# Attention stage: the last values of a group moved behind the next group's first scores, gating and variance moved into the next group, the norm moved to GpSimd

### What does this kernel compute?

```python
def _lion_attention(r, k, v, w):          # per head, T = 256 rows of one sequence
    cs = cumsum(w); cs_b = cs - w
    cf = clip(cs - cs[T//2], -60, 60); cb = clip(cs_b - cs_b[T//2], -60, 60)
    A_f = (r * exp(cf)) @ (k * exp(-cf)).T
    A_b = (r * exp(-cb)) @ (k * exp(cb)).T
    return where(i >= j, A_f, A_b) @ v

dxprev = 0.5 * (left(x) + right(x)) - x
xxx = tanh((x + dxprev * maa_x) @ maa_w1)            # five groups of 32
xw, xk, xv, xr, xg = x + dxprev * (maa + xxx_f @ maa_w2_f)
r, k, v, g = xr @ W_r.T, xk @ W_k.T, xv @ W_v.T, silu(xg @ W_g.T)
w = -exp(time_decay + tanh(xw @ dec_w1) @ dec_w2)
y = _lion_attention(r, k, v, w)
y = (y - mean8(y)) * rsqrt(var8(y) + 64e-5) * ln_w + ln_b      # over a head's 8 channels
x1 = layernorm(x + (y * g) @ W_o.T)
top2, weights = top_k(softmax(x1 @ gate_w), 2)       # rows are then sent to their experts
```

### Which lines change?

It reorders the lists of all engines in the first attention stage. The last product with the values of a group (round 7) is issued behind the first scores of the next group. The square, the variance, the deviation, the gating, the projection and the sums of group n-1 go into rounds 0 to 5 of group n. The mix input of a group is computed one group earlier. ScalarE copies y to SBUF before it squares it, so that the bank is free; Ln and Exp of y share one table that is loaded ahead. The deviation and the norm of the rows, and the copy of the normed rows, are done by GpSimd (add, pow, four tensor_scalars, copy). The gating has two VectorE operations in place of three, and the running sums do without the subtraction and the middle copies. Loops on TensorE, ScalarE and SyncE are written out.

```diff
 TensorE, one group
+            def step(n):
+                more = n + 1 < NG
                 for m in range(2 * GT):
...
+                    scores(n, m)
+                    if m:
+                        attend(n, m - 1)
+                    elif n:
+                        attend(n - 1, 2 * GT - 1)
+                    if m == 0:
+                        states(n)
+                    if m == 1 and n:
+                        variance(n - 1)
+                    if more:
+                        if m == 0:
+                            mix_hidden(n + 1)
+                        elif m == 1:
+                            first_factors(n + 1)
+                        elif m == 2:
+                            last_factors(n + 1)
+                        elif m == 3:
+                            decay_and_values(n + 1)
+                        elif m == 4:
+                            decay_logits(n + 1)
+                        elif m == 5:
+                            gate(n + 1)
+                        elif m == 6:
+                            keys(n + 1)
+                        elif m == 7:
+                            turn_keys(n + 1)
+                    if m == 4 and n:
+                        project_out(n - 1)
-                attend(2 * GT - 1)
-                if not last:
-                    turn_keys(n + 1, 1 - b)
-                pe.wait_ge(s_sq, n + 1)
-                mm(X2, C["mean8"], sq[:], start=True, stop=True).then_inc(s_var, 1)
-                if not last:
-                    states(n + 1)

 GpSimd
+            def norm(n):
+                b = n % 2
+                pool.wait_ge(s_z, n + 1)
+                then(nc.gpsimd.tensor_scalar(vr[:], mv[:, :, 1], LN_EPS, None, ALU.add))
+                if n:
+                    pool.wait_ge(s_pick, n)
+                nc.gpsimd.tensor_tensor(rsv[:], vr[:], power[:].broadcast_to([P, GT]), ALU.pow).then_inc(s_lsd, 1)
...
+                for t in range(GT):
+                    i = nc.gpsimd.tensor_scalar(xo[b][0][:, t, 0:P], z[:, t, :], mv[:, t, 0:1], rsv[:, t:t + 1],
+                                                ALU.subtract, ALU.mult)
+                i.then_inc(s_xo, 1)
+                pool.wait_ge(s_xo, n + 1)
+                nc.gpsimd.tensor_copy(xo[b][1][:, :, 0:P], xo[b][0][:, :, 0:P]).then_inc(s_xb, 1)
...
             for n in range(NG):
+                if n >= 2:
+                    scatter(n - 2)
+                if n + 1 < NG:
+                    mask_values(n + 1)
+                if n:
+                    norm(n - 1)

 ScalarE: in round 0 squares(n - 1), in round 1 deviation(n - 1)
+            def squares(n):
+                act.wait_ge(s_y, n + 1)
+                op(ysb[:], Y, ACT.Copy)
+                op(sq[:], Y, ACT.Square).then_inc(s_sq, 1)
+            def deviation(n):
+                nc.scalar.preload_act_table_set("natural_log_exp_and_others")
+                act.wait_ge(s_var, n + 1)
+                op(sd[:], X2, ACT.Ln, bias=eps[:, 0:1]).then_inc(s_lnv, 1)
+                act.wait_ge(s_lnv, n + 1)
+                op(rs[:], sd[:], ACT.Exp, scale=-0.5).then_inc(s_sd, 1)

 VectorE, behind the diagonal of round m
+                    if m == 0:
+                        state_mask(n)
+                        if n >= 2:
+                            choose(n - 2)            # waits for s_lsd of GpSimd
+                    elif m == 1:
+                        if more:
+                            factor(0, n + 1)
+                            factor(1, n + 1)
+                        spread(n, 1)
+                    elif m == 2:
+                        if more:
+                            for f in (2, 3, 4):
+                                factor(f, n + 1)
+                    elif m == 3:
+                        if n:
+                            gated(n - 1)
+                        if n >= 2:
+                            dispatch(n - 2)
+                    elif m == 4:
+                        if more:
+                            running_sums(n + 1)
+                    elif m == 5:
+                        if n:
+                            sums(n - 1)
+                    elif m == 6:
+                        if more:
+                            gate(n + 1)
+                            scale_keys(n + 1)
...
+                    elif m == 7:
+                        if more:
+                            spread(n + 1, 0)
+                            if n + 2 < NG:
+                                mix_input(n + 2)
-                dve.wait_ge(s_sd, n + 1)
-                then(v.tensor_tensor(ya[:], Y, rs[:], ALU.mult))
-                then(v.tensor_scalar(ya[:], ya[:], lnwb[:, 0:1], lnwb[:, 1:2], ALU.mult, ALU.add))
-                v.tensor_tensor(yn[:], ya[:], gs[b][:], ALU.mult).then_inc(s_yn, 1)
-                if not first and not last:
-                    norm(n - 1, 1 - b, r - 1)
```

More of the change, by code:

```diff
@@ L101, in constant_columns @@
     return {k: (a - start, b - start) for k, (a, b) in where.items() if start <= a and b <= end}, slice(start, end)
[L104 to L124, removed]
 def tile_table(v, then, run, C, cnt, over, base, skipped, le, lt, ef, ends, NT, route):
@@ L188, in lion_stage @@
         nb = sb("nb", [P, GTOK])
+        uf = sb("uf", [P, GTOK])
+        ysb = sb("ysb", [P, GTOK])
+        Ec = sb("Ec", [P, GSEQ, SEQ + 1])
+        power = sb("power", [P, 1])
+        vr = sb("vr", [P, GT])
         xin = sb("xin", [P, GTOK])
@@ L283, in lion_stage @@
         s_padr, s_tab, s_pads, s_mw = sem("lion_pad_row"), sem("lion_tile_table"), sem("lion_pads_out"), sem("lion_expert_weights_in")
-        s_dve, s_act = sem("lion_vector_steps"), sem("lion_scalar_steps")
+        s_dve, s_pool = sem("lion_vector_steps"), sem("lion_pool_steps")
         block = ctx.enter_context(nc.Block())
[L288 to L295, removed]
         @block.sync
         def _(sp):
-            one = lambda rows, n: rows[bass.ds(n, 1)].rearrange("g p t c -> (g p) t c")
-            load_x = lambda n, b: sp.dma_start(xp[b][:, :, 1:SEQ + 1],
-                                               xT_rows[bass.ds(n, 1)].rearrange("g p s t -> (g p) s t")).then_inc(s_x[b], 16)
+            one = lambda rows, n: rows[n]
+            load_x = lambda n: sp.dma_start(xp[n % 2][:, :, 1:SEQ + 1], xT_rows[n]).then_inc(s_x[n % 2], 16)
             sp.wait_ge(s_zero, 4)
-            load_x(0, 0)
+            load_x(0)
             loads = [(con[:], consts[:, columns]), (maa[:], w["maa"]), (maa_w1[:], w["maa_w1"]),
@@ L342, in _, with store_rows @@
[L342 to L353, removed]
+            def store_rows(n):
+                sp.wait_ge(s_xo, n + 1)
+                sp.dma_start(o_rows[n], xo[n % 2][0][:, :, 0:P]).then_inc(s_out[n % 2], 16)
@@ new lines, in _ @@
+            spread_values(0)
+            for n in range(NG):
+                if n + 1 < NG:
+                    spread_values(n + 1)
+                if n == 0:
+                    sp.wait_ge(s_xf, NF)
+                    sp.wait_ge(s_xgp, 1)
+                    load_x(2)
+                if n and n + 1 < NG:
+                    sp.wait_ge(s_z, n)
+                    sp.dma_start(xr[(n + 1) % 2][:], x_rows[n + 1]).then_inc(s_xr[(n + 1) % 2], 16)
+                if n + 3 < NG:
+                    sp.wait_ge(s_sc, 8 * n + 7)
+                    load_x(n + 3)
+                if n:
+                    store_rows(n - 1)
+                if n == NG - 3:
@@ L373, in _ @@
             pe.wait_ge(s_zero, NZ)
[L375 to L410, removed]
@@ L412, in turn_keys, with mix_hidden, first_factors @@
-            def turn_keys(k, b):
+            def mix_hidden(k):
+                pe.wait_ge(s_xin, k + 1)
+                mm(X1, maa_w1[:, 0:P], xin[:], start=True, stop=True)
+                mm(X0[0:D_MIX, :], maa_w1[:, P:P + D_MIX], xin[:], start=True, stop=True).then_inc(s_h, 1)
+            def first_factors(k):
+                pe.wait_ge(s_ht, k + 1)
+                for f, bank_f in enumerate((X0, X1)):
+                    rows = slice(D_MIX * f, D_MIX * f + D_MIX)
+                    mm(bank_f, maa_w2[rows, 0, :], hid1[rows, :], start=True, stop=True).then_inc(s_mm, 1)
@@ L451, in _ @@
             spare = lambda t: S4[:, t, 320:320 + NE]
[L453 to L466, removed]
-                            i = mm(Y[32 * g:32 * g + 32, t * P + 32 * q:(t + 1) * P], vx[b][:, 4 * t + q, 32 * g:32 * g + 32],
-                                   at[m % 2][:, g, q % 2, 0:k], start=False, stop=False, skip_group_check=True)
-                        for g in range(4 if q else 0):
-                            i = mm(Y[32 * g:32 * g + 32, t * P:t * P + 32 * q], vx[b][:, 4 * t + q, 32 * g:32 * g + 32],
-                                   at[m % 2][:, g, q % 2, k:P], start=False, stop=(q == 3), skip_group_check=True)
-                    if m == 7:
-                        i.then_inc(s_y, 1)
@@ new lines, in scores @@
+            def scores(n, m):
```

(66 more changed lines are left out.)

501 lines of the change are left out of this document (239 added, 262 removed).

### What did one profiled run look like?

One profiled execution on the slowest core, in us unless ns is written; L12 is line 12 of the kernel. 1 busy time (PEld: TensorE's weight loads), 2 busy tenths in 40 slices (PEclk: granted clock), 3 DMA queues, 4 the chain that ended last, 5 costly groups with the idle time before them and its releaser, 6 DMA issues. The chain is left out here.

```text
span 1455.0 us, 34737 instructions
## 1 busy us (share of the span) xinstructions
PE 971.9 (67%) x12845; PEld 719.9 (49%) x12846; DVE 777.2 (53%) x2285; ACT 584.6 (40%) x1135; POOL 559.8 (38%) x564
## 2 busy tenths in 40 slices
PE   6776877787754999915555485888245665541996
PEld 2554554555543999802232364788013433331885
DVE  3555776667553555517878576111234555442565
ACT  1444444544432555526666522111133433330664
POOL 0111213320343444434535100100246688874676
PEclk9888987888656999956777787765566666555998
DMA  3112221222512222121322214111711111101110
GB/s 92 31 44 52 54 64 39 68 52 57 164 37 61 59 60 57 45 85 44 102 64 67 54 53 59 19 26 18 236 29 37 40 55 43 37 8 41 52 53 27
DMA packets 159861, 83.13 MB, mean 57 GB/s; under 512 B 63731, under 2 KB 149721, under 8 KB 159600
## 3 DMA queue, kind: packets, MB, share of 16 engines
q1 hardware_dynamic: 153072, 68.57, 18.5%
q0 software_dynamic: 6656, 12.70, 2.7%
HBM read 52.66 MB, written 29.61 MB: 57 GB/s over the span
## 5 line engine op out<-in xcount | busy, mean ns | idle before, releaser
L570 POOL TENSOR_TENSOR a_vx<-a_vx,a_con 128x2048 f32<-128x2048 f32 x8 | 36.2, 4524 | 286.3 <-DMA a_vx<-lion_values 286.3
L1065 ACT ACTIVATE bx_h<-bx_up,bx_cur 128x128 f32<-128x128 f32 x288 | 82.1, 368 | 101.7 <-PE bx_up L1036 101.7
L649 ACT ACTIVATE a_at<-a_scores 128x1024 f32<-128x1024 f32 x64 | 65.3, 1020 | 113.8 <-PE a_scores L500 113.6
L994 POOL DMA_INDIRECT chosen_b<-bx_ys,bx_to x72 | 74.5, 1035 | 90.5 <-DVE bx_ys L1108 89.2
L495 PE MATMUL a_scores<-a_rk,a_kx 32*128 32x128 f32 (+3 forms) x1024 | 65.1, 333 | 57.9 <-DVE a_at L841 55.5
L2073 POOL TENSOR_TENSOR g_stt<-g_ssq,g_powers 128x64 f32<-128x64 f32 x8 | 84.9, 10608 | 44.4 <-DVE g_ssq L2261 33.1
L495 PEld LDWEIGHTS a_scores<-a_rk,a_kx 32*128 32x128 f32 x1024 | 49.0, 225 | 84.0 <-DVE a_at L841 69.2
L1036 PE MATMUL bx_up<-bx_xT,bx_cur 128*128 128x128 f32 x576 | 82.8, 288 | 2.1 <-DVE bx_cur L1081 1.1
L562 POOL DMA_INDIRECT regions_b<-a_xo,a_seat x64 | 63.6, 994 | 48.8 <-DVE a_seat L813 27.7
L1018 PE MATMUL bx_down<-bk_w,bx_h 128*128 x576 | 81.7, 285 | 0.4 <-ACT bx_h L1065 0.4
L1036 PEld LDWEIGHTS bx_up<-bx_xT,bx_cur 128*128 128x128 f32 x576 | 71.4, 195 | 10.7 <-issue 3.6
(11 more groups left out here) (414 smaller groups left out, 2729.1 us busy)
## 6 DMA issues: line engine op xcount, KB each, us to landing
a_vx<-lion_values SPq DMA_DIRECT2D x32, 256.0 KB, 4.5
bx_xs<-regions_b SPq DMA_DIRECT2D x72, 65.0 KB, 1.8
bk_w<-in_b_w SPq DMA_DIRECT2D x16, 256.0 KB, 6.2
c_part<-chosen_b SPq DMA_DIRECT2D x16, 256.0 KB, 3.8
g_X<-rows SPq DMA_DIRECT2D x16, 256.0 KB, 3.6
dk_w<-in_d_w SPq DMA_DIRECT2D x16, 256.0 KB, 6.1
dx_xs<-regions_d SPq DMA_DIRECT2D x40, 65.0 KB, 1.8
a_xp<-in_a_xT SPq DMA_DIRECT2D x8, 256.0 KB, 5.2
```

Source lines behind the costliest of these rows:

```text
L570: nc.gpsimd.tensor_tensor(vx[b][:], vx[b][:], C["vhead"].unsqueeze(1).broadcast_to([P, GTOK // 32, P]), ALU.mult).then_inc(s_vx, 1)
L649: op(at[m % 2][:], S4[:, :, 0:320].rearrange("p g (q k) -> p g q k", q=2)[:, :, :, 0:P], ACT.Copy).then_inc(s_ata, 1)
L994: nc.gpsimd.indirect_dma_start(dest, bass.IndirectOffsetOnAxis(ap=to[u][:, 0:1], axis=0), ys[u][:], None, bounds_check=dest.shape[0] - 1, ...
L1065: i = op(h[u % 2][:, f, :], BU[u % 2][:, f * P:(f + 1) * P], act_fn, bias=cur[u % 2][:, FC * P + f:FC * P + f + 1])
```

### How long did it take before?

| | |
|---|---|
| median of 3 runs | 1455.25 us (1450.02 to 1455.26) |
| the profiled execution's own time | 1456.81 us |
| its span | 1455.0 us |
| busy share of the span: TensorE, VectorE, ScalarE, GpSimd | 67%, 53%, 40%, 38% |
| mean granted clock of TensorE | 0.763 |
| first scores copied / last (L649) | 48.9 us / 411.0 us |
| y squared in the first and the last group (L662) | 83.7 us / 414.1 us |

### What was expected?

The boundary between groups was taken as the bound: about 6 us saved on each of seven, 42 us, and perhaps 3 us at the end, give 1455 - 45 = 1410 us, range 1390 to 1437.

### Faster or slower?

Run time went down by 3.0%.

The change makes the kernel faster: a median of 1413.74 us in four runs (1399.48 to 1419.71) against 1455.26 us (1450.02 to 1463.79) for the kernel before beside it, a ratio of 0.9695 (95% interval 0.9604 to 0.9786). Six more runs of the same kernel in a later comparison gave 1410.91 us and 0.9665 (0.9626 to 0.9703).

What follows compares the result with a forecast made beforehand.

Steps and rivals of the forecast that it cites:

- The boundary bounds the group: Between groups, last diagonal to second round's scores takes 13.7 us, a round otherwise 4 to 5; about 6 us saved each.
- 2.5 us of VectorE work less in a group: Per group, VectorE loses norm, subtraction and one gating operation, about 2.5 us; ScalarE gains a copy of about 0.6 us.
- The floor: Per group, TensorE's 36.5 us, less any gain from a clock above 0.86, plus some 3 us small waits: about 39.5.
- The last values behind the first scores: At the boundary, last values, states and mix products fill TensorE during the first copy; its idle there was 6.54 us.
- A group had taken 45.6 us: Before the change, one square of y to the next, 226.55 to 272.16 us, was taken as a group's length.
- 3 us at the end: At the end, a table load and a gating step go, saving perhaps 3 us more.
- The norm and the power on GpSimd cost nothing: GpSimd's power for four columns costs under 1 us, and GpSimd is busy only 13.64 us of 50.
- The rival forecast: Norm behind the mask, which awaits the values' DMA, stalls VectorE's choice, say 8 us, every group: 1465 us; slower 0.06.

### Why was the prediction right, and what it had not seen?

The main cause, as the traces show it: TensorE waits less. Averaged over five groups of a profile, it stood idle 11.1 us of a group before the change and 4.6 after (4.2 in a second profile), while its busy time stayed near 36 us (36.6 before, 35.3 and 36.7 after). Of these 6.5 us, 5.3 were saved at the boundary, where the second round's scores had waited for a diagonal behind Ln, Exp, gating and norm. Another 2.2 were saved between the copies of rounds 5 and 6 (counted from 0), where VectorE had held TensorE up with the dispatch of rows and the running sums in one list; new waits of 1 us between rounds 2 and 5 stand against that.

Edits that put parts back show that the change needs two things. One is the place of the chain from the square of y to the gating. With this chain put back ahead of the next group's first copy, the kernel took 1415.9 us; the same edit put the last values ahead of the first scores, which alone brings the changed kernel from 1410.9 to 1395.7 us, so the chain costs 20 us. The other is VectorE's work spread evenly: with the choice of experts, the dispatch and the running sums put back as they were, the kernel took 1429.6 us, 19 us more than the changed one. With both put back it took 1451.5 us (0.997 of the kernel before), and the gain of some 45 us was gone.

The time came back by another way, though. The kernel with both put back idles 6.7 us a group on TensorE, not 11.1, and is busy 40.2 us, not 36.6, at a lower granted clock (0.77 over 100 to 390 us; before 0.83 over 100 to 400). So these runs show what the changed kernel can't do without. They don't show that the two parts are all that the kernel before lacked.

The size was forecast well. 1410 us were predicted, from a group of 39.5 us; measured were 1413.7 and, repeated, 1410.9 us, from a group of 39.2 us on average (40.0 in the second profile). Point by point:

- *The boundary bounds the group, 6 us are saved on each of seven, and a round otherwise costs 4 to 5 us.* Right in the sum and, in the main, in the cause. The starts of ScalarE's copies of the scores, averaged over five groups of one profile each, give this (us a group; the busy and idle times of TensorE are from windows of the same stretches):

| stretch | before | after | last values first | chain put back, last values first | lists put back | both put back |
|---|---|---|---|---|---|---|
| boundary: last round, round 0 to 1 | 16.72 | 13.02 | 9.85 | 14.37 | 10.96 | 13.39 |
| round 1 to 2 | 7.65 | 4.58 | 4.58 | 3.54 | 6.44 | 6.73 |
| rounds 2 to 7 | 23.35 | 22.27 | 23.40 | 22.76 | 25.66 | 26.68 |
| group | 47.72 | 39.87 | 37.83 | 40.68 | 43.05 | 46.80 |
| TensorE idle at the boundary | 8.64 | 3.37 | 1.96 | 3.62 | 2.32 | 3.22 |
| TensorE idle in the group | 11.09 | 4.62 | 2.83 | 4.52 | 5.16 | 6.65 |
| TensorE busy in the group | 36.63 | 35.25 | 35.00 | 36.16 | 37.89 | 40.15 |
| end of the stage | 454.3 | 398.6 | 385.2 | 404.2 | 424.3 | 448.6 |

  A second profile of the changed kernel gives 13.30, 4.58, 23.02 and 40.90, so differences of 1 us between columns are not to be read. The boundary lost 5.3 us of waiting and got only 3.7 us shorter, because the first mixing products moved into it from round 1, which is 3.1 us shorter without them and the projection. What was wrong is that other rounds cost 4 to 5 us. From round 1 to 2 it took 7.65, all of it busy on TensorE, and from round 5 to 6 5.9, with TensorE idle for 2.2. The prediction had counted 2.5 us of VectorE work less in a group, and not asked in which round what is left would stand. (VectorE's busy time fell only from 30.8 to 30.3 us, for the time that it is held by GpSimd counts as busy.)
- *The floor is TensorE's 36.5 us, plus some 3 us of small waits: 39.5.* The sum held: 35.3 and 4.6 us, in the second profile 36.7 and 4.2. So the waits came out larger than 3 us, and one cause of them had not been foreseen: GpSimd's mask of the values (4.5 us) holds VectorE's spread of the keys, 3.67 us instead of 1.13. To delay the mask only moved the wait to the mix input (4.90 us instead of 0.70), at 1404.4 us.
- *Why the two parts don't add.* VectorE's lists put back cost 3.2 us a group in the changed kernel (43.05 against 39.87) and 6.1 where the chain is back too (46.80 against 40.68). In the second case the stretch from round 1 to 2 grows by 3.2 us and not by 1.9, and the boundary, which got 2.1 us shorter in the first case, by only 1.0. Each part alone finds its slack in the other. Of the 6.9 us that a group loses with both put back, 2.0 are waits of TensorE and 4.9 its longer busy time: behind the stretches in which it waits, from round 1 to 2 (idle 2.2 us) and from 5 to 6 (1.2), stand some at a lower clock. From round 6 to 7 the same 69 products took 3.6 us at a granted clock of 1.00 in the changed kernel and 5.9 at 0.59 in this one. Why the clock was lower in this kernel than in the one before, which waits more, stays open.
- *What was not taken apart.* With the chain back in its place, TensorE idles 3.6 us at the boundary and not 8.6. So what the boundary gained comes in large part from something else that the change did, and no edit separates it: the chain is shorter (one table load of 1.28 us where there were two, no norm on VectorE, one gating operation less), and the mixing products are there to fill TensorE.
- *The last values behind the first scores fill TensorE during the first copy.* Wrong in sign. They could have filled the wait for the spread keys, which lies ahead of the first scores. With the last values issued first the kernel took 1395.7 us, 15 us less than the change, and TensorE's waits for these keys fell from 13.3 us (10.6 in the second profile) to 6.2 us, in the stretch from 100 to 370 us.
- *A group had taken 45.6 us.* This was read from a short one; the mean of seven was 47.2. The error of 1.6 us a group, 11 us in all, stands against a stage gain in the profiles of 48 to 56 us, where 45 were forecast. That the total came out so close to 1410 us is in part luck: the stages behind vary by as much.
- *3 us at the end.* 1.1 us: from the last square to the end of the stage 40.2 us before, 39.1 after.
- *The norm and the power on GpSimd cost nothing.* The power of four columns took 1.05 us, not under 1. The scalings take 0.9 us each there; back on VectorE they left the ratio as it was (0.9655). The rival forecast, in which the norm behind the mask holds up the choice of experts in every group and the time ends at 1465 us, did not come; the choice waited for GpSimd's power only behind the last two groups, 1.0 and 3.1 us.
- Of the loops written out, which the prediction had left out of the sum: the kernel before with its loops written out took 1450.2 us, some 3 to 4 us less, and by its interval anything from nothing to 8.

What stays open besides: the spread of 10 to 20 us between runs of one kernel. Of the 16 us between two profiled executions of the changed kernel, 7.8 lie in the stage and 7.1 in one behind it with unchanged code. In the stage, the same round 3 to 4 took 5.2 us in groups where the granted clock was 1.00 and 6.3 to 6.6 where it was 0.60 to 0.63, so the clock has its share.

### What carries over to other kernels?

Where engines run their lists in order in rounds, write down each engine's work for every round, not for the group: a saving on one boundary and a list that is too long in one round can each hide behind the other, and are worth most together. Ask of a long round which engine is busy throughout: it may be another than the one with the longest list. When parts of a change are put back, look where the time comes back, and compare with a kernel that differs in that part alone. Before an operation is put behind another, ask which of the two has its inputs first: the product that is ready belongs ahead of the one that waits. An engine that looks idle, such as GpSimd, can still slow its neighbour: look at the duration of the same operation beside it and away from it.

### What did the runs show of the hardware?

- VectorE was held by GpSimd's mask of the values, an operation on SBUF, in three forms: the spread of keys as a multiplication by a scalar (3.67 us for four, 1.13 away from the mask), as one of two tensors (4.03 against 1.42), and the mix input of two SBUF tensors (4.90 against 0.70). In the changed kernel the first of the four took 2.88 us, from 194.90, and ended 0.15 us behind the mask, which ended at 197.63. Products of VectorE that read PSUM took 0.68 to 0.69 us beside the same mask. The trace agrees for these three with the exclusive lock that the Trainium skill's page "SBUF — State Buffer", section "Who interferes with whom", states. It does not show every GpSimd operation to hold VectorE: the mix input took 0.70 us at 199.20, beside GpSimd's four scalings (199.10 to 202.91).
- GpSimd's power cost 1047 ns for 128x4 and 10601 ns for 128x64: 16 times the columns for 10 times the time, so a small one costs more than its share.
- GpSimd took 898 ns for a scaling of 128x128; on VectorE four in a row took 1.11 us, 278 ns each.
- Behind the 3.29 us wait the eight products of the states took 2.08 us at a granted clock of 0.50, and 1.16 us at 1.00 where the wait was 0.87: a wait of TensorE can be paid a second time at the lower of its two clock levels (1.2 and 2.4 GHz).
